# Mixture of experts: an inverse slot table by matrix products, rows gathered and scattered tile by tile in the expert loop, and 12 shared steps at the end

## The chip, the cores and the metric

The kernel runs as one program on 1 core of one Trainium2 chip. The metric is device time of a run in microseconds (us). TensorE is called PE, VectorE DVE, ScalarE ACT, GpSimd POOL and SyncE SP.

## What is computed

Two transformer layers over 2048 tokens (2 x 1024) of width 256, float32: a layer norm and attention (16 heads, position biases) and then a layer norm and a mixture of experts; again a layer norm and attention (latent keys and values, rope), and a layer norm and a mixture of experts. Each part is added to `x`. The mixture of experts, of which both layers have one:

```python
scores = jax.nn.softmax(t @ gate_w.T, axis=-1)
weights, indices = jax.lax.top_k(scores, TOP_K)      # 2 of 16 experts
for e in range(N_EXPERTS):
    w_e = jnp.sum(jnp.where(indices == e, weights, 0.0), axis=-1)
    y = y + _swiglu(t, w1[e], w3[e], w2[e]) * w_e[:, None]
z = _swiglu(t, sw1, sw3, sw2)                        # shared by all tokens
return (y + z).reshape(shape)
```

`_swiglu` is `(silu(t @ wa.T) * (t @ wb.T)) @ wo.T`; an expert is 176 wide, the shared part 352, which the kernel handles as two pieces of 176.

## The kernel before, in words

All engines run streams written by hand, ordered by semaphores. `X` (16 tiles of 128 tokens) stays in SBUF. The mixture of experts (`experts` of each engine, `route` of POOL) is a chain of **steps** q, one tile of 128 rows each: PE multiplies the rows by the first weights (`up`, L1441), ACT takes silu (L706), DVE multiplies the halves (`hidden`, L1009), PE transposes (`turn_h`, L1464), ACT copies (L718), PE multiplies by the second weights (`down`, L1477), and DVE takes the result out. Three steps overlap: in step q PE issues `up(q)`, `turn_h(q-1)`, `down(q-2)`. `turn_h(q)` waits for `hidden(q)`.

There are 32 shared steps (2 for each token tile; DVE adds the result to `X`, L1016) and 48 expert steps (`NTILE`; DVE copies the result to `ys`, L1090). Here 28 shared steps (`NSH`) come first, then the 48 expert steps, then 4 shared ones (`NTAIL`). I call the 28 the front, and what follows the expert steps the tail. `COUNT_AT` is 5.

While the front runs, DVE works out the top two experts of each token, and for each a **slot** in one of 48 tiles that hold rows of one expert each (L1071 to L1076, between the shared steps). POOL then scatters all rows of the normalised input `XN` to DRAM array `slots` (32 indirect DMAs, L556; the array was filled with zeros by one DMA during attention). When all 32 have landed, SP loads tile after tile (`xs`, L437), PE transposes it (`turn_x`, L1455), and after the step SP stores `ys` to `outs` (L444). When all 48 are stored, POOL gathers the two rows of each token (`yg`, 32 indirect DMAs, L563; buffers for 4 token tiles), and DVE adds them with their weights to `X` (`combine` of a token tile: two operations, L1123). In layer 0 DVE normalises each 4 token tiles right after (the layer norm of attention 1, L861 to L876, with a square root on ACT, L643); PE transposes the result (L1249) and computes a latent block for each 4 tiles (L1530). Then attention 1 begins (`absorb`, L1549). In layer 1 SP stores `X` to the output, 4 tiles at a time.

```python
for q in range(NSH):
    up(q, q % 2, None)
    if q == NSH - 1:
        pe.wait_ge(m["eid"], 1)
        pe.wait_ge(m["w_in"], 16 * 3)
        turn_x(0, 0, None)
    if q >= 1:
        turn_h(q - 1, 1 - q % 2)
    if q >= 2:
        down(q - 2, q % 2, None)
```

## Time and profile before

| | us |
|---|---|
| median of 3 runs | 2004.12 (1996.85 to 2005.5) |
| the profiled execution, its own time | 2001.28 |
| its span, first to last instruction | 1999.4 |

| engine | busy us | share of the span |
|---|---|---|
| PE, matmuls | 1710.6 | 86% |
| DVE | 1033.7 | 52% |
| ACT | 755.0 | 38% |
| POOL | 512.9 | 26% |

Mean granted clock of PE: 0.924 of 2.4 GHz. The chain of work that ended last is PE 63%, DVE 13%, issue 8%, DMA 7%, POOL 6%, ACT 2%; the scatter to `slots` (L556) has 3% of the span in it. The share of busy time averages over stages with different limits, so a stage is read by its timeline: what an engine's idle time before an instruction ended on. The mixture of experts of layer 0 runs from about 587 to 857 us, that of layer 1 from about 1729 to the end.

### The profile page before, as it was taken

To read this page: it belongs to the slowest core of one execution; us is meant where nothing else is said; L and a number is where in the kernel's file an instruction comes from. 1 tells how busy PE (TensorE), PEld (TensorE's weight loads), DVE (VectorE), ACT (ScalarE), POOL (GpSimd) and SP (SyncE) were. 2 spreads that over 40 slices of the span, in tenths; PEclk is the share of its full clock that TensorE was granted. 3 is DMA by queue.
4 is the path that set the end of the run, shared out by engine and by line. 5 is a ranking of instruction groups with operands and counts; after the bars stand their busy time and mean duration, and the time that the engine had idled before them with its cause. 6 is when DMAs were issued, how large, how long until landed. Compare 5 with 4: busy or idle time off the path is not lost.

```text
span 1999.4 us, 30561 instructions
## 1 busy us (share of the span) xinstructions
PE 1710.6 (86%) x9200; PEld 1130.1 (57%) x9201; DVE 1033.7 (52%) x2013; ACT 755.0 (38%) x1646; POOL 512.9 (26%) x504
## 2 busy tenths in 40 slices
PE   4888888898879899568899989998999996889991
PEld 3544454454567566335666656665666675666660
DVE  6655655665355222645656565656565652542223
ACT  1034333344422222126454545554555552222220
POOL 2000000000005000654535443534354530060006
PEclk9699999999959899769999999999999998699995
DMA  4233321233362222400210021001100101622224
GB/s 126 55 90 85 91 63 44 69 84 90 127 196 71 80 89 87 143 3 9 34 17 12 12 36 17 12 12 36 17 12 12 34 12 14 196 85 78 90 81 129
DMA packets 114528, 127.39 MB, mean 64 GB/s; under 512 B 52908, under 2 KB 98092, under 8 KB 113420
## 3 DMA queue, kind: packets, MB, share of 16 engines
q1 hardware_dynamic: 108268, 109.12, 21.3%
q0 software_dynamic: 6144, 16.79, 2.6%
q8 instruction: 65, 1.06, 0.3%
q14 instruction: 51, 0.42, 0.1%
HBM read 62.54 MB, written 29.49 MB: 46 GB/s over the span
## 4 chain that ended last, share of the span: by engine, by line
PE 63%; DVE 13%; issue 8%; DMA 7%; POOL 6%; ACT 2%; SPq 1%; DVEq 0%; ACTq 0%; POOLq 0%
PE PS L1441 8%; PE PS L1587 8%; PE PS L1477 6%; PE PS L1612 5%; PE PS L1599 5%; PE PS L1542 4%; PE PS L1270 4%; DVE MXP L908 3%; POOL slots L556 3%; PE PS L1562 3%; PE PS L1306 3%; PE PS L1290 3%; PE PS L1351 2%; DMA rows<-rc 2%; PE PS L1330 1%
## 5 line engine op out<-in xcount | busy, mean ns | idle before, releaser
L1150 DVE TENSOR_REDUCE mneg<-PS 128x1 f32<-128x128 f32 (+7 forms) x256 | 193.3, 756 | 251.1 <-PE PS L1590 248.7
L659 ACT ACTIVATE PT<-PS 128x1024 f32<-128x1024 f32 (+1 forms) x192 | 153.7, 809 | 220.7 <-PE PS L1294 132.1
L770 ACT ACTIVATE P<-PS,mneg 128x128 f32<-128x128 f32 (+7 forms) x256 | 189.7, 741 | 100.8 <-DVE mneg L1150 98.5
L908 DVE TENSOR_REDUCE MXP<-PS 128x4 f32<-128x512 f32 x288 | 188.9, 687 | 41.5 <-PE PS L1272 40.0
L1599 PE MATMUL PS<-ident,P 128*128 128x128 f32 x1152 | 177.7, 280 | 36.7 <-DVE PT L1157 29.1
L1270 PE MATMUL PS<-KS,QS 128*128 128x512 f32 (+3 forms) x384 | 154.4, 457 | 29.7 <-DVE MXP L908 17.9
L778 ACT ACTIVATE PT<-PS 128x512 f32<-128x512 f32 (+1 forms) x192 | 104.3, 543 | 192.7 <-PE PS L1599 191.7
L1477 PE MATMUL PS<-W,hT 88*128 (+1 forms) x640 | 170.4, 389 | 3.6 <-ACT hT L718 1.8
L1587 PE MATMUL PS<-KH,QH 128*128 128x512 f32 (+3 forms) x384 | 158.2, 467 | 12.0 <-issue 8.6
L706 ACT ACTIVATE sg<-PS 128x176 f32<-128x176 f32 x160 | 50.8, 318 | 302.9 <-PE PS L1441 302.9
L1542 PE MATMUL PS<-XT,WQ 128*128 128x512 f32 x256 | 136.0, 657 | 32.9 <-ACT r L756 22.2
L1599 PEld LDWEIGHTS PS<-ident,P 128*128 128x128 f32 x1152 | 126.1, 143 | 54.0 <-DVE PT L1157 35.8
L583 POOL TENSOR_TENSOR F<-r,rope 128x512 f32<-128x512 f32 x80 | 117.1, 1464 | 151.2 <-ACT r L756 151.2
L1009 DVE TENSOR_TENSOR hb<-sg,PS 128x176 f32<-128x176 f32 x160 | 54.0, 338 | 188.5 <-PE PS L1464 130.3
L1441 PE MATMUL PS<-W,xTs 128*128 x384 | 139.7, 487 | 9.2 <-issue 9.0
L563 POOL DMA_INDIRECT yg<-outs,slot x64 | 61.6, 963 | 327.1 <-DMA outs<-ys 308.1
L1612 PE MATMUL PS<-PT,CA 128*64 128x256 f32 (+1 forms) x1280 | 142.7, 365 | 0.8 <-DVE PT L1157 0.8
L1290 PE MATMUL PS<-QS,KS 128*128 128x512 f32 (+2 forms) x384 | 119.4, 397 | 12.9 <-DMA QS<-mh 12.6
L586 POOL TENSOR_TENSOR F<-F,r 128x512 f32<-128x512 f32 x80 | 103.0, 1288 | 86.2 <-DVE r L1143 85.2
L556 POOL DMA_INDIRECT slots<-XN,slot x64 | 62.4, 975 | 238.7 <-DVE slot L1076 219.8
L1477 PEld LDWEIGHTS PS<-W,hT 88*128 88x128 f32 x640 | 109.8, 191 | 22.2 <-issue 12.6
L1270 PEld LDWEIGHTS PS<-KS,QS 128*128 128x128 f32 x384 | 78.8, 207 | 74.3 <-DVE MXP L908 59.5
(159 smaller groups left out, 3027.7 us busy)
## 6 DMA issues: line engine op xcount, KB each, us to landing
W<-in_w_dram SPq DMA_DIRECT2D x6, 2816.0 KB
QS<-QKs SPq DMA_DIRECT2D x128, 128.0 KB, 2.4
KS<-QKs SPq DMA_DIRECT2D x128, 128.0 KB, 2.4
xs<-slots SPq DMA_DIRECT2D x96, 128.0 KB, 2.0
outs<-ys SPq DMA_DIRECT2D x96, 128.0 KB, 1.7
NB<-rows SPq DMA_DIRECT2D x128, 64.0 KB, 3.5
slots<-zeros SPq DMA_DIRECT2D x1, 6144.0 KB, 20.4
wqn<-in_wqn_dram SPq DMA_DIRECT2D x5, 512.0 KB, 4.5
```

The lines of the kernel that those rows point to most:

```text
L659: nc.scalar.activation(PT[:, s % 4, :, lo:QC], PS[:, 2 * (s % 2):2 * (s % 2) + 2, lo:QC], ACT.Exp, scale=0.25).then_inc(a0["probs"], 1)
L770: nc.scalar.activation(P1[:, s % 4, 0:unit_width(s)], scored, ACT.Exp, bias=mneg1[:, s % 4:s % 4 + 1], accum_out=sum1[:, j % 2, 2 * h + i: ...
L908: nc.vector.reduce_max(MXP[:, h, 4 * u:4 * u + 4], PS[:, 4 + i % 2, :].rearrange("p (b k) -> p b k", k=P), AXX).then_inc(a0["max_taken"], 1)
L1150: nc.vector.reduce_max(mneg1[:, s % 4:s % 4 + 1], scored, AXX, negate=True).then_inc(a1["maxed"], 1)
L1270: last = nc.tensor.matmul(out, QS[:, par, h, qt * P:(qt + 1) * P], KS[:, par, h, k0 * P:(k0 + blocks) * P], start=True, stop=not diag)
L1290: last = nc.tensor.matmul(PS[:, bank, wide(lo):QC], KS[:, par, h, kt * P:(kt + 1) * P], QS[:, par, h, qc * QC + wide(lo):(qc + 1) * QC], s ...
L1441: last = nc.tensor.matmul(PS[:, b, 0:2 * HID], x[kc], w[kc], start=(kc == 0), stop=(kc == 1))
L1477: last = nc.tensor.matmul(PS[:, 6 + b, 0:D], hT[:, b, half, :], w[half], start=(half == 0), stop=(half == 1))
L1542: last = nc.tensor.matmul(bank, WQ[:, heads + "ab".index(use[1]), kc, :], XT[:, kc, lo:lo + QC], start=(kc == 0), stop=(kc == 1))
L1587: nc.tensor.matmul(PS[:, bank, at:at + width], q[:, p, h, queries], k[:, b, k0:k0 + width], start=start, stop=(q is QL and bank != parts[- ...
L1599: last = nc.tensor.transpose(PS[:, 4 + t % 2, k * P:(k + 1) * P], P1[:, u % 4, (k0 + k) * P:(k0 + k + 1) * P], ident[:])
L1612: last = nc.tensor.matmul(psO[64 * h:64 * h + 64, lo:2 * P], CA[:, b * TB + kt, :], PT1[:, j % 2, h, kt, lo:2 * P], start=(kt == 0), stop= ...
```

## The change

- The slot of a token is turned round: a **table from slot to row**. DVE splits each slot into tile and row (L1089 to L1091 of the changed kernel), writes one-hot matrices `oneR` (128 x 16 x 128) and `owner` (128 x 16 x 48), and `Mv`, `owner` times the number of the token (constant table `numbers`) and times its weight. PE multiplies them (`invert`, 16 products of 128 x 128 by 128 x 96 for each of the two choices, in steps 11 and 12). DVE makes from the result, for each slot, the row to read, the row to write and the weight (`src_row`, `dst_row`, `wS`).
- SP stores `XN` as it is to `xrows`, one DMA of 2 MB. POOL gathers the rows of tile g+4 and scatters the result of tile g-2 in turn, with indirect DMAs, through the whole expert loop (96 in each layer, where there were 64). `ys` has 4 buffers, and DVE multiplies by the weight there (`ts` in place of a copy). DVE's loop is written out.
- The scattered rows lie in token order, so SP loads `yg` (8 buffers) by 16 plain DMAs of 256 KB, once all 48 tiles are stored. `combine` is two plain additions.
- `NTAIL` is 12 in place of 4, so the front has 20 shared steps. `combine(i)` stands at fixed places among the tail's steps.
- Every layer norm takes its inverse square root on DVE (a bit shift and three Newton steps) in place of ACT's square root.

```diff
-NTAIL = 4
+NTAIL = 12
...
+        xrows = [nc.dram_tensor(f"xrows{n}", [1 + T, D], F32, kind="Internal").ap() for n in range(2)]
+        yrows = [nc.dram_tensor(f"yrows{n}", [2 * T + NTILE * P, D], F32, kind="Internal").ap() for n in range(2)]
...
-            sp.dma_start(slots.rearrange("(g p) d -> p g d", p=P), zeros[:, None, :].to_broadcast([P, NTILE, D])).then_inc(zero_in, 16)
+            for n in range(2):
+                sp.dma_start(xrows[n][0:1, :], zeros[0:1, :]).then_inc(zero_in, 16)
...
-                def load(g, j):
...
-                def store(g, j):
...
-                sp.wait_ge(m["scattered"], 16 * 2 * NT)
...
+                sp.wait_ge(LN[1 + 2 * layer]["xn"], NT)
+                sp.dma_start(xrows[layer][1:1 + T, :].rearrange("(t p) d -> p t d", p=P), XN[:]).then_inc(m["xn_out"], 16)
+            def results(m, layer):
+                for b in range(4):
+                    sp.wait_ge(m[f"stored{b}"], 16 * NTILE // 4)
+                for i in range(NT):
+                    if i >= 8:
+                        sp.wait_ge(m["added"], 2 * (i - 7))
+                    rows = yrows[layer][0:2 * T, :].rearrange("(j t p) d -> t p j d", j=2, p=P)
+                    sp.dma_start(yg[:, i % 8], rows[i]).then_inc(got[i % 8], 16)
...
-            def route(m, after=None):
...
-                        nc.gpsimd.indirect_dma_start(slots, bass.IndirectOffsetOnAxis(slot[:, j, i:i + 1], 0), XN[:, i, :], None).then_inc(m["scattered"], 16)
...
-                        nc.gpsimd.indirect_dma_start(yg[:, i % 4, j, :], None, outs, bass.IndirectOffsetOnAxis(slot[:, j, i:i + 1], 0)).then_inc(m[f"got{i % 4}"], 16)
...
+            def route(m, layer):
+                def gather(g):
+                    nc.gpsimd.indirect_dma_start(xs[:, g % 4, :], None, xrows[layer], bass.IndirectOffsetOnAxis(src_row[:, g:g + 1], 0)).then_inc(m[f"xs{g % 4}"], 16)
+                def scatter(g):
+                    pool.wait_ge(m["y"], NSH + g + 1)
+                    nc.gpsimd.indirect_dma_start(yrows[layer], bass.IndirectOffsetOnAxis(dst_row[:, g:g + 1], 0), ys[:, g % 4, :], None).then_inc(m[f"stored{g % 4}"], 16)
+                pool.wait_ge(zero_in, 32)
+                pool.wait_ge(m["xn_out"], 16)
+                pool.wait_ge(m["ids"], 1)
+                for g in range(4):
+                    gather(g)
+                for g in range(NTILE):
+                    if g + 4 < NTILE:
+                        pool.wait_ge(m["t"], g + 1)
+                        gather(g + 4)
+                    if g >= 2:
+                        scatter(g - 2)
+                scatter(NTILE - 2)
+                scatter(NTILE - 1)
...
-                    act.wait_ge(ln["var"], g + 1)
-                    nc.scalar.activation(rs[:, 1, tiles], rs[:, 0, tiles], ACT.Sqrt).then_inc(ln["sd"], 1)
...
-                link(nc.vector.reciprocal(rs[:, 2, cols], rs[:, 1, cols]))
...
+                var, bits, t, y = rs[:, 0, cols], rsi[:, 0, cols], rs[:, 2, cols], rs[:, 1, cols]
+                link(nc.vector.tensor_scalar(var, mv[:, cols, 1], EPS, None, ALU.add))
+                link(nc.vector.tensor_scalar(bits, var.bitcast(I32), 1, None, ALU.logical_shift_right))
+                link(nc.vector.tensor_scalar(y.bitcast(I32), bits, -1.0, 1597463007.0, ALU.mult, ALU.add))
+                for _ in range(3):
+                    link(nc.vector.scalar_tensor_tensor(t, y, -0.5, y, ALU.mult, ALU.mult))
+                    link(nc.vector.tensor_tensor(t, t, var, ALU.mult))
+                    link(nc.vector.scalar_tensor_tensor(y, t, 1.5, y, ALU.add, ALU.mult))
...
-                    nc.vector.tensor_copy(slot[:, j, :], rt[:, 6 + j]).then_inc(m["slot"], 1)
+                    link(ts(gi[:, j], rt[:, 6 + j], 1.0 / P, -127.0 / 256, ALU.mult, ALU.add))
+                    link(nc.vector.tensor_copy(gf[:, j], gi[:, j]))
+                    link(nc.vector.scalar_tensor_tensor(rf[:, j], gf[:, j], -float(P), rt[:, 6 + j], ALU.mult, ALU.add))
+                    tt(oneR[:, j], rf[:, j, :, None].to_broadcast([P, NT, P]), small[:, None, SMALL - P:].to_broadcast([P, NT, P]), ALU.is_equal)
+                    here = owner[:].rearrange("p (t a) b -> p t (a b)", t=NT)
+                    link(tt(here, gf[:, j, :, None].to_broadcast([P, NT, NTILE]), small[:, None, SMALL - P:SMALL - P + NTILE].to_broadcast([P, NT, NTILE]), ALU.is_equal))
+                    tt(Mv[:, j, :, 0:NTILE], here, numbers[:, NT * j:NT * j + NT, None].to_broadcast([P, NT, NTILE]), ALU.mult)
+                    tt(Mv[:, j, :, NTILE:], here, rt[:, 2 + j, :, None].to_broadcast([P, NT, NTILE]), ALU.mult).then_inc(m["inv_in"], 1)
+                    dve.wait_ge(m["inv_in"], j + 1)
...
+                dve.wait_ge(m["inv"], 1)
+                number = PS[:, 2, 0:NTILE]
+                link(ts(far[:, 0], number, T + 0.5, None, ALU.is_gt))
+                link(ts(far[:, 1], number, 0.0, None, ALU.is_equal))
+                link(tt(far[:, 1], far[:, 1], numbers[:, 2 * NT:], ALU.mult))
+                nc.vector.scalar_tensor_tensor(src_row[:], far[:, 0], -float(T), number, ALU.mult, ALU.add)
+                nc.vector.scalar_tensor_tensor(dst_row[:], number, -1.0, far[:, 1], ALU.add, ALU.add)
+                nc.vector.tensor_copy(wS[:], PS[:, 2, NTILE:2 * NTILE]).then_inc(m["ids"], 1)
+                dve.wait_ge(m["ids"], 1)
+                def tile_out(q):
+                    g = q - NSH
                     dve.wait_ge(m["d"], q + 1)
...
-                    nc.vector.tensor_copy(ys[:, b, :], PS[:, 6 + b, 0:D]).then_inc(m["y"], 1)
...
+                    if g >= 4:
+                        dve.wait_ge(m[f"stored{g % 4}"], 16 * (g // 4))
+                    ts(ys[:, g % 4, :], PS[:, 6 + q % 2, 0:D], wS[:, g:g + 1], None, ALU.mult).then_inc(m["y"], 1)
+                def out(q):
+                    if NSH <= q < NSH + NTILE:
+                        tile_out(q)
                     else:
...
-                with dve.Fori(0, NTILE // 2 - 2) as k:
...
-                    dve.wait_ge(m[f"got{i % 4}"], 32 * (i // 4 + 1))
+                        shared_out(q)
+                def combine(i):
+                    dve.wait_ge(m["y"], (2 * i if 2 * i < NSH else 2 * i + NTILE) + 2)
+                    dve.wait_ge(got[i % 8], 16 * (NT // 8 * layer + i // 8 + 1))
                     for j in range(2):
                         if j:
                             dve.wait_ge(m["added"], 2 * i + 1)
-                        nc.vector.scalar_tensor_tensor(X[:, i, :], yg[:, i % 4, j, :], rt[:, 2 + j, i:i + 1], X[:, i, :], ALU.mult, ALU.add).then_inc(m["added"], 1)
+                        tt(X[:, i, :], X[:, i, :], yg[:, i % 8, j, :], ALU.add).then_inc(m["added"], 1)
                     if next_norm and i % 4 == 3:
                         dve.wait_ge(m["added"], 2 * i + 2)
                         layer_norm(next_norm, i // 4, 4)
+                for q in range(COUNT_AT + 8, NSH):
+                    shared(q)
+                for q in range(NSH, STEPS + 2):
+                    if q < STEPS:
+                        hidden(q, q % 2)
+                    out(q - 2)
+                    for i in range(NT):
+                        behind = max(3 + i * (NTAIL - 2) // NT, 2 * i - NSH + 3)
+                        if q == NSH + NTILE + behind:
+                            combine(i)
...
+                def invert(j):
+                    pe.wait_ge(m["inv_in"], j + 1)
+                    for i in range(NT):
+                        last = nc.tensor.matmul(PS[:, 2, 0:2 * NTILE], oneR[:, j, i, :], Mv[:, j, i, :], start=(j == 0 and i == 0), stop=(j == 1 and i == NT - 1))
+                    if j:
+                        last.then_inc(m["inv"], 1)
...
+                    if q in (COUNT_AT + 6, COUNT_AT + 7):
+                        invert(q - COUNT_AT - 6)
```

Where the instructions stand, first **DVE in the front**, at the slots of the first choice. Before:

```order
L1074 TENSOR_TENSOR R<-R 128x256
L1075 TENSOR_REDUCE rt<-R 128x16
L1076 CAST slot<-rt 128x16
L1009 TENSOR_TENSOR hb<-sg,PS 128x176
L1016 TENSOR_TENSOR X<-X,PS 128x256
```

Changed:

```order
L1087 TENSOR_TENSOR R<-R 128x256
L1088 TENSOR_REDUCE rt<-R 128x16
L1089 TENSOR_SCALAR gi<-rt 128x16
L1090 CAST gf<-gi 128x16
L1091 SCALAR_TENSOR_TENSOR rf<-gf,rt 128x16
L1092 TENSOR_TENSOR oneR<-rf,small 128x2048
L1094 TENSOR_TENSOR owner<-gf,small 128x768
L1095 TENSOR_TENSOR Mv<-owner,numbers 128x16x48
L1096 TENSOR_TENSOR Mv<-owner,rt 128x16x48
L1022 TENSOR_TENSOR hb<-sg,PS 128x176
L1029 TENSOR_TENSOR X<-X,PS 128x256
```

One small operation became seven, four of them over 768 to 2048 columns, ahead of the shared step 10 (`hb`); the same stands ahead of step 11 for the second choice.

**DVE in the tail of layer 0**, changed, from the last `hb` before the first combines to the next step behind the first layer norm (only its ends are shown in full):

```order
L1022 TENSOR_TENSOR hb<-sg,PS 128x176
L1029 TENSOR_TENSOR X<-X,PS 128x256
L1136 TENSOR_TENSOR X<-X,yg 128x256 x4
L1022 TENSOR_TENSOR hb<-sg,PS 128x176
L1029 TENSOR_TENSOR X<-X,PS 128x256
L1136 TENSOR_TENSOR X<-X,yg 128x256 x4
L875 BN_STATS stats<-X 128x6 x4
L878 BN_AGGR mv<-stats 128x2 x4
L881 TENSOR_SCALAR rs<-mv 128x4
L882 TENSOR_SCALAR rsi<-rs 128x4
L883 TENSOR_SCALAR rs<-rsi 128x4
L885 SCALAR_TENSOR_TENSOR rs<-rs 128x4
```

Before, all shared steps of the tail but one addition pair stood ahead of the combines; now 8 of them stand behind combines and layer norms.

## Rows read from the trace of the kernel before

**Rows 1.** Windows: busy us of each engine, granted clock, DMA share
```profile
core 0: us, PE busy (x) PEld busy (x) DVE busy (x) ACT busy (x) POOL busy (x), PEclk, DMA share, GB/s
...
664.00:800.00 136.00, 130.00 (x561) 85.58 (x560) 35.49 (x93) 40.08 (x139) 0.00 (x0) 1.00 0.26 84
...
1943.00:1999.00 56.00, 11.89 (x55) 8.75 (x53) 20.12 (x44) 3.19 (x11) 30.49 (x32) 0.62 0.40 121
```

**Rows 2.** Timeline of PE, layer 0: start, us, what, [idle, releaser]
```profile
612.70 1.35 PE L1441 MATMUL PS<-W,XT 128*128 128x352 f32 x4
...
649.02 1.35 PE L1441 MATMUL PS<-W,XT 128*128 128x352 f32 x4
658.29 0.66 PE L1455 MATMUL PS<-ident,xs 128*128 128x128 f32 x2 [7.92 <-DMA xs<-slots]
...
660.88 2.29 PE L1441 MATMUL PS<-W,xTs 128*128 x4
...
664.31 1.35 PE L1441 MATMUL PS<-W,xTs 128*128 x4
```

**Rows 3.** Timeline of POOL, layer 0: last scatter, a gather
```profile
653.65 0.97 POOL L556 DMA_INDIRECT slots<-XN,slot  x1 [0.30 <-issue]
...
830.23 1.14 POOL L563 DMA_INDIRECT yg<-outs,slot  x1 [0.31 <-issue]
```

**Rows 4.** Timeline of PE, layer 1: step 11, first expert, first tail step
```profile
1755.50 1.35 PE L1441 MATMUL PS<-W,XT 128*128 128x352 f32 x4
...
1803.44 2.55 PE L1441 MATMUL PS<-W,xTs 128*128 x4
...
1943.70 1.35 PE L1441 MATMUL PS<-W,XT 128*128 128x352 f32 x4
```

**Rows 5.** Timeline of DVE, layer 0: operations of 16, 176 and 768 columns
```profile
606.63 0.17 DVE L1061 TENSOR_SCALAR tl<-carry 128x16 f32<-128x16 f32 x1
...
612.87 0.33 DVE L1009 TENSOR_TENSOR hb<-sg,PS 128x176 f32<-128x176 f32 x1
...
615.51 0.95 DVE L1079 TENSOR_TENSOR owner<-tl,small 128x768 f32<-128x768 f32 x1
```

**Rows 6.** Timeline of PE, layer 0, gate matmuls, then transposes
```profile
569.57 1.73 PE L1412 MATMUL PS<-gw,XT 128*128 128x16 f32 x8
571.14 1.09 PE L1249 MATMUL PS<-ident,XN 128*128 128x128 f32 x4
```

**Rows 7.** Timeline of DVE: tail layer norm, layer 0; last combine, layer 1
```profile
822.80 1.40 DVE L861 BATCH_NORM_STATS2 stats<-X 128x6 f32<-128x256 f32 x4
...
824.66 0.18 DVE L866 TENSOR_SCALAR rs<-mv 128x4 f32<-128x4 f32 x1
...
826.33 1.46 DVE L876 TENSOR_SCALAR XN<-X,mv,rs 128x256 f32<-128x256 f32 x4
827.72 3.77 DVE L1123 SCALAR_TENSOR_TENSOR X<-yg,rt,X 128x256 f32<-128x256 f32 x8
...
1993.02 1.00 DVE L1123 SCALAR_TENSOR_TENSOR X<-yg,rt,X 128x256 f32<-128x256 f32 x2 [1.39 <-DMA yg<-outs,slot]
```

**Rows 8.** Timeline of PE, layer 0, first tail step to attention 1
```profile
800.92 1.35 PE L1441 MATMUL PS<-W,XT 128*128 128x352 f32 x4
...
856.18 1.97 PE L1249 MATMUL PS<-ident,XN 128*128 128x128 f32 x8 [3.91 <-DVE XN L876]
858.88 3.65 PE L1530 MATMUL PS<-XT,wc 128*64 128x512 f32 x4 [0.73 <-issue]
...
862.46 3.68 PE L1549 MATMUL PS<-wkT,wqn 128*128 128x64 f32 x16
```

**Rows 9.** Issues of DMAs: KB each, median us to landing
```profile
xs<-slots SPq DMA_DIRECT2D x48, 128.0 KB, 2.0
...
slots<-XN,slot POOLq DMA_INDIRECT x32, 2.4
...
slots<-zeros SPq DMA_DIRECT2D x1, 6144.0 KB, 20.4
```

More of the change, by code:

```diff
@@ L147 @@
 NTILE = 48
+SMALL = 16 + 16 * 16 + NTILE * 16 + P
 NE = 18
@@ L192, in build @@
         ones = sb("ones", [P, P])
-        small = sb("small", [P, 16 + 256 + NTILE * 16])
+        small = sb("small", [P, SMALL])
+        numbers = sb("numbers", [P, 2 * NT + NTILE])
         zeros = sb("zeros", [P, D])
@@ L303, in build @@
         pool_ready = sem("pool_ready")
-        LN = [{k: sem(f"ln{n}_{k}") for k in ("var", "sd", "xn", "t", "xt")} for n in range(4)]
+        LN = [{k: sem(f"ln{n}_{k}") for k in ("xn", "t", "xt")} for n in range(4)]
         v_ready = sem("v_ready"); v_taken = sem("v_taken"); bo_added = sem("bo_added")
@@ L312, in build @@
         moe = [{k: sem(f"m{n}_{k}") for k in (
[L313 to L315 removed]
+            "w_in", "gate_in", "shared_in", "logits", "shifted", "exps", "onehot", "counted", "eid", "inv_in", "inv", "ids", "xn_out",
+            "u", "sg", "h", "ht", "hT", "d", "y", "t", "xT", "xs0", "xs1", "xs2", "xs3", "stored0", "stored1", "stored2", "stored3",
+            "added")} for n in range(2)]
+        got = [sem(f"moe_got{i}") for i in range(8)]
         a1 = {k: sem("a1_" + k) for k in (
@@ L377, in _ @@
             sp.dma_start(before[:], A["c_before"]).then_inc(const_in, 16)
-            sp.dma_start(small[:], A["c_small"].to_broadcast([P, 16 + 256 + NTILE * 16])).then_inc(const_in, 16)
+            sp.dma_start(small[:], A["c_small"].to_broadcast([P, SMALL])).then_inc(const_in, 16)
+            sp.dma_start(numbers[:], A["c_numbers"]).then_inc(const_in, 16)
             sp.dma_start(bvb[:], A["bv"].to_broadcast([P, D])).then_inc(w_in, 16)
@@ L996, in _, with experts @@
                     add_out(8, "end", use, 1, 1)
-            def experts(m, n, next_norm=None):
+            def experts(m, layer, next_norm=None):
                 def bc(a):
@@ L1083, in experts @@
                 nc.vector.tensor_copy(eid[:], eidf[:]).then_inc(m["eid"], 1)
-                def tile_out(q, b):
-                    dve.wait_ge(m["d"], q + 1)
-                    if not isinstance(q, int) or q >= NSH + 2:
-                        dve.wait_ge(m[f"stored{b}"], 16 * ((q - NSH) // 2) if isinstance(q, int) else stored)
-                    nc.vector.tensor_copy(ys[:, b, :], PS[:, 6 + b, 0:D]).then_inc(m["y"], 1)
-                for q in range(COUNT_AT + 8, NSH):
-                    shared(q)
@@ L1094, in experts @@
-                for q in range(NSH, NSH + 4):
-                    hidden(q, q % 2)
-                    if q < NSH + 2:
-                        shared_out(q - 2)
-                    else:
-                        tile_out(q - 2, q % 2)
-                with dve.Fori(0, NTILE // 2 - 2) as k:
-                    for j in range(2):
-                        q = NSH + 4 + 2 * k + j
-                        hidden(q, j)
-                        stored = 16 * k + 16
-                        tile_out(q - 2, j)
```

90 lines of the change are left out of this document (27 added, 63 removed).

## The prediction

> **What bounds the kernel now.** I read the windows first. In the expert loop PE has matmuls in flight for 130 of 136 us at a granted clock of 1.00, DVE is busy for 35 of them and POOL for none; in the last 56 us PE is busy for 12 and POOL for 30 [rows 1]. So the loops belong to PE, and what can be won lies around them. The timeline of PE shows the first place: behind the last shared step of the front it is idle for 7.92 us until the first rows arrive, and its next steps run at the lower clock (`up` 2.29 us instead of 1.35) [rows 2]. The rows are late because POOL issues 32 scatters one by one, 0.97 us each and 0.30 between them, the last at 653.65 [rows 3]. The second place is the tail. From the first tail step at 800.92 to attention 1 at 862.46 pass 61.5 us [rows 8], and from 1943.70 to the end of the span, 1999.4, 55.7 us [rows 4]: 32 gathers at the same 1.25 us pace the combines. In layer 1 nothing else is left at the end; in layer 0 DVE has the layer norms besides.
>
> I call S the start of the first tail step. 16 shared steps from 612.70 to 649.02 give 2.27 us a step [rows 2].
>
> **The change, part by part.**
>
> *Front.* Eight shared steps leave it and come back in the tail. Step 20, now the first expert step, would follow step 11 after 9 x 2.27 = 20.4 us. On PE's path come:
> - The products: 32 in a layer, each two records (eight gate records are four products). Eight gate records take 571.14 - 569.57 = 1.57 us, 0.20 each, though only 16 columns stream [rows 6]; the load of 128 weight columns sets that. With 96 columns I take 0.21: 64 x 0.21 = 13.4 us. Below, 0.20; above, the 0.34 of a record of 352 columns (1.35 us for four) [rows 2], 21.6 us.
> - DVE ahead of step 10: three small operations at 0.2 each, and between 176 and 768 columns an operation grows from 0.33 to 0.95 us, 1.05 ns a column [rows 5], so 2.3 us for 2048 columns, and three of 768 at 0.98: 0.6 + 2.3 + 2.9 = 5.8, less the cast that goes (0.2). Before, `hidden(10)` was done at 613.2 [rows 5], and PE asked for it when `up(11)` had been issued, near 613.9 [rows 2]; 5.6 later it is 618.8 and, with the semaphore, 619.1, so PE now stands for 5.2 us. Below, 3, if PE's own steps are late by then; above, 8, if operations with repeated columns run slower than rows 5 say. The second choice costs DVE as much again, but PE is then in the first half of the products (6.7 us) and waits for nothing.
> - The first transposes, 0.4.
>
> The rows are early now: the table is ready after the last product, with six DVE operations on 48 columns (0.2 each), some 25 us behind step 11, the step 20 at 39; a gather needs 3 us. The store of `XN` (2 MB; 6 MB of 1 KB rows took 20.4 us [rows 9]) is done before. So layer 0 starts its experts at 612.70 + 20.4 + 13.4 + 5.2 + 0.4 = 652.1 instead of 660.88 [rows 2], and layer 1 at 1794.9 instead of 1803.44 [rows 4]: 8.8 and 8.5. The slow first steps behind the old idle time are won as well (3.43 us to the next step, 2.9 in the mean), but the new gap of 5.2 us may cool PE too. I take 0.5 off each: **-16.3**.
>
> *Expert loop.* POOL has two DMAs a tile: 2 x 1.27 = 2.54 us, or 2.9 if both come behind a wait like the one of 1.14 + 0.31 [rows 3]. A tile takes PE (800.92 - 660.88)/48 = 2.92. The gather of tile g+4 goes out about 3 tiles ahead of its use, and lands 2.4 us after issue like the scatters [rows 9]; `ys` has 4 buffers. Hidden: **0**, with PE as its cover; per 0.1 us that the pair exceeds 2.92, 9.6 us are lost over both layers. The bytes a tile are as before. The multiplication in `ts` costs what the copy did.
>
> *Tail of layer 1.* The last expert result comes out in the third step behind S, by my count of the three overlapping parts at 2 x 2.27 + 0.7 = 5.2 us. Its scatter lands 2.4 later [rows 9], SP's first load of 256 KB (128 KB took 2.0 [rows 9]) some 3 more: the first combine at S + 11. DVE then has 16 combines at 0.9 (two additions at 0.45; a multiply-add was 0.47 [rows 7]), 8 shared steps at 0.8 and the last two additions, 0.9: 21.7, so S + 33. PE's own pace gives 12 x 2.27 + 4 = S + 31. The output follows as before, 1999.4 - 1994.0 = 5.4 [rows 7]: S + 38.4 instead of S + 55.7: **-17.3**. The loads, 256 KB at 300 KB a us, keep ahead of DVE.
>
> *Tail of layer 0.* Here DVE has four layer norms too. One took 827.72 - 822.80 = 4.92 us, 1.67 of it from L866 to L876 [rows 7]; 12 small operations at 0.2 make 2.4, so 5.7 now. From S + 11: 14.4 + 6.4 + 0.9 + 4 x 5.7 = 44.5, the last `XN` at S + 55.5; it was at S + 55.9. So DVE wins nothing, for it carries 8 shared steps more. And PE: its last step needs `hidden` of step 59 of the tail count, behind 13 combines and 3 layer norms, S + 46; it is free at S + 47.5, and only then begins the transposes and latent blocks that it used to do in DVE's gaps. A group of four tiles takes 862.46 - 856.18 = 6.3 us at the lower clock (the latent block alone 3.65) [rows 8], about 4.4 at the higher. Four groups: attention 1 begins at S + 65 to S + 73, and I take S + 69.5, for the PE was half idle before: **+8** against 61.5. Bounds 0 (all hidden) and +12.
>
> *Layer norm at the start.* Four groups in a row on DVE, 0.9 more each without ACT between, and POOL's and DVE's next work waits for the last: **+3.5**. In front of both mixtures of experts the first group comes 0.9 later, and the second no longer waits behind ACT's copies: 0. The table loads of ACT that go lay in its idle time; the zero fill of 6 MB too.
>
> **Sum**: -16.3 - 17.3 + 8 + 3.5 = -22.1 on the profiled execution's 2001.28: 1979. The median of the runs is 0.1% above that execution, so I leave it there.
>
> One rule speaks for another sum. The gate records stream 16 columns in 0.20 us at the clock of the front [rows 6]. The Trainium skill, "TensorE: Matmul & The Clock Gate", section "Back-to-back issue gap", gives some 81 ns a matmul for a steady stream with 128 columns and a weight load each. By that rule the products would cost 64 x 0.081 = 5.2 us a layer and the kernel would take about 1963. The page's figure is measured for bf16, the records here are float32, and they contradict it; so the rule is a rival and not the sum.
>
> **The rivals.**
> - *Cheap tail or cheap products (1963).* PE finds its gaps in the tail of layer 0 and the higher clock, so that term is 0 instead of +8; or the products take 5.2 us a layer, -16. For the first speaks that only 27 of the tail's 47 us on PE are steps; against it that the order of PE is fixed, and the transposes stand behind the last step. The page's rule above belongs here.
> - *POOL paces the loop (slower).* The waits of the two DMAs add up: each waits for PE or DVE, then issues. The point is a pair of 2.92 us; at 3.15 the gain is gone, at 3.25 the kernel is 0.5% slower, and with 0.3 us more at each wait (3.5 us) the loops take 96 x 0.58 = 56 us more: 2035. For it speak 2.54 to 2.9 us in a slot of 2.92; against it that once POOL is behind, its waits have passed and cost nothing.
> - *The gain is used up (no change, 1997).* Products at 0.34 a record (+16 in both layers), or the tail of layer 0 at +12 with stalls of 8 us in the front and a cold PE behind each.
> - *The change does not do what it says (2004).* The rows would still be late, for instance because the store of `XN` hangs behind the weight loads on SP's queue. Its cover is 25 us and more, so I give it no chance of its own.
>
> **How the numbers follow.** A measurement of this kernel tells 0.5%, 10 us, from no change. Forecast (1970 to 1992): 0.62. Cheap tail or products: 0.16. POOL as pace: 0.12, a quarter of it still within 0.5%. Used up: 0.10, most of it within 0.5%. Faster: 0.62 + 0.16 + 0.02 = 0.80; same 0.11; slower 0.09. The range reaches from 1960, the cheap cases, to 2006, where the used-up cases lie.
>
> **What would show it.** No idle time over 1 us of PE ahead of the first expert step, but some 5 us ahead of the transpose of step 10; 64 records of the products at about 0.21; POOL at 85 to 90% in the loops, tiles at 2.9 us; in the tail of layer 1 combines without waits for DMA and the end near S + 38; in the tail of layer 0 DVE busy throughout from S + 11, and attention 1 later behind S than before. It is wrong if tiles take over 3.0 us, if the first `yg` is later than S + 14, or if the tail of layer 0 is the shorter one.

## The result, and the profile after

The changed kernel takes 1940.47 us (1936.69 to 1943.57, 4 runs) against 2003.92 before: a ratio of 0.969 (95% interval 0.966 to 0.972). 1979 (1960 to 2006) was forecast, so it is faster as said, but by 63 us instead of 22. The profiled execution took 1942.26 us with a span of 1940.4, 59.0 less than before. By the starts of PE's first instruction at each place:

| stretch | before | after | difference | forecast |
|---|---|---|---|---|
| start to the first transposes ahead of experts, layer 0 | 565.19 | 573.38 | +8.2 | +3.5 |
| from there to the first expert step, layer 0 | 95.69 | 81.03 | -14.7 | |
| the same, layer 1 | 96.09 | 80.87 | -15.2 | both -16.3 |
| first expert step to first tail step, layer 0 | 140.04 | 127.05 | -13.0 | |
| the same, layer 1 | 140.26 | 127.52 | -12.7 | both 0 |
| tail of layer 0, to attention 1 | 61.54 | 64.85 | +3.3 | +8 |
| attention 1, to the transposes ahead of experts | 844.89 | 850.27 | +5.4 | 0 |
| tail of layer 1, to the end of the span | 55.7 | 35.4 | -20.3 | -17.3 |

The two loops, for which no change was forecast, hold 25.7 us.

Timeline of PE in the front of layer 0, changed kernel (`up` L1472, `turn_h` L1495, `down` L1508, products L1454; answers [rows 2]):

```profile
618.89 1.35 PE L1472 MATMUL PS<-W,XT 128*128 128x352 f32 x4
...
625.05 0.65 PE L1495 MATMUL PS<-ident,hb 128*88 128x128 f32 x2 [4.82 <-DVE hb L1022]
625.50 1.91 PE L1508 MATMUL PS<-W,hT 88*128 88x256 f32 x4
627.20 5.39 PE L1454 MATMUL PS<-Mv,oneR 128*128 128x96 f32 x32
632.43 1.38 PE L1472 MATMUL PS<-W,XT 128*128 128x352 f32 x4
...
634.73 3.71 PE L1454 MATMUL PS<-Mv,oneR 128*128 128x96 f32 x32
638.27 1.38 PE L1472 MATMUL PS<-W,XT 128*128 128x352 f32 x4
...
654.41 1.35 PE L1472 MATMUL PS<-W,xTs 128*128 x4
```

And DVE, what stands ahead of `hb` of step 10 (answers [rows 5]):

```profile
619.60 2.29 DVE L1092 TENSOR_TENSOR oneR<-rf,small 128x2048 f32<-128x2048 f32 x1
621.81 0.95 DVE L1094 TENSOR_TENSOR owner<-gf,small 128x768 f32<-128x768 f32 x1
622.80 0.96 DVE L1095 TENSOR_TENSOR Mv<-owner,numbers 128x768 f32<-128x768 f32 x1
623.67 0.95 DVE L1096 TENSOR_TENSOR Mv<-owner,rt 128x768 f32<-128x768 f32 x1
624.66 0.34 DVE L1022 TENSOR_TENSOR hb<-sg,PS 128x176 f32<-128x176 f32 x1
```

DVE is as slow as forecast and PE stands 4.82 us for it. Behind the gap the clock is down: `down` takes 1.91 instead of 1.03, the first 32 records 5.23 on the path, the second 32 3.54. The first expert step now follows without a gap, and the next after 2.49, where the slow 3.43 was [rows 2].

The tails: PE in layer 0, DVE's last `XN` there, then DVE in layer 1 (answers [rows 8] and [rows 7]).

```profile
781.46 1.35 PE L1472 MATMUL PS<-W,XT 128*128 128x352 f32 x4
...
829.93 1.04 PE L1272 MATMUL PS<-ident,XN 128*128 128x128 f32 x8
...
842.60 1.09 PE L1272 MATMUL PS<-ident,XN 128*128 128x128 f32 x8
844.48 1.90 PE L1563 MATMUL PS<-XT,wc 128*64 128x512 f32 x4 [0.79 <-issue]
846.31 2.00 PE L1582 MATMUL PS<-wkT,wqn 128*128 128x64 f32 x16
```

```profile
835.95 1.38 DVE L889 TENSOR_SCALAR XN<-X,mv,rs 128x256 f32<-128x256 f32 x4
```

```profile
1915.84 0.88 DVE L1136 TENSOR_TENSOR X<-X,yg 128x256 f32<-128x256 f32 x2 [1.17 <-DMA yg<-yrows]
...
1936.13 0.88 DVE L1136 TENSOR_TENSOR X<-X,yg 128x256 f32<-128x256 f32 x2
```

In layer 0 PE's last shared work ends at S + 48.5 (829.93 - 781.46) and four groups follow in 16.4 us; DVE's last `XN` ends at 837.33, S + 55.9, so PE sets the end. The first of the four groups takes 5.2 us, with a wait of 2.30 in it that the profile puts down to the load of attention 1's weights (`wvT`); the other three take 3.7 to 3.8. In layer 1 the first combine starts at S + 10.9 and the last ends at S + 32.0 (S = 1904.97), without a wait for DMA behind the second.

### The profile page after: what moved, and what is told of

The parts are those of the page before. It is cut to its first block, busy times and chain, and to the rows that moved or that the text cites. A ratio compares the mean times of both kernels' runs of the same rounds, so it can differ in the third digit from the quotient of the medians.

```text
span 1940.4 us, 30099 instructions
## 1 busy us (share of the span) xinstructions
PE 1710.0 (88%) x9328; PEld 1146.3 (59%) x9329; DVE 1068.5 (55%) x2121; ACT 744.2 (38%) x1628; POOL 576.5 (30%) x568
## 4 chain that ended last, share of the span: by engine, by line
PE 66%; DVE 14%; DMA 8%; issue 6%; POOL 2%; SPq 2%; ACT 1%; DVEq 0%; ACTq 0%; POOLq 0%
PE PS L1472 10%; PE PS L1620 7%; PE PS L1508 7%; PE PS L1645 5%; PE PS L1632 5%; PE PS L1575 5%; DMA rows<-rc 4%; PE PS L1293 4%; DVE MXP L921 3%; PE PS L1595 3%; PE PS L1329 3%; PE PS L1313 3%; PE PS L1374 2%; PE PS L1495 2%; PE PS L1353 2%
## 5 line engine op out<-in xcount | busy, mean ns | idle before, releaser
L1632 PE MATMUL PS<-ident,P 128*128 128x128 f32 x1152 | 177.3, 280 | 31.7 <-DVE PT L1180 24.2
L563 POOL DMA_INDIRECT xs<-xrows,src_row x96 | 93.1, 970 | 307.7 <-DVE wS L1113 257.9
L1508 PE MATMUL PS<-W,hT 88*128 (+1 forms) x640 | 168.5, 387 | 0.0
L1632 PEld LDWEIGHTS PS<-ident,P 128*128 128x128 f32 x1152 | 125.8, 143 | 49.0 <-DVE PT L1180 30.9
L1472 PE MATMUL PS<-W,xTs 128*128 x384 | 135.2, 474 | 5.8 <-issue 5.8
L545 POOL COPY VS<-V 128x64 f32 (+1 forms) x64 | 12.6, 247 | 411.3 <-PE PS L1329 383.5
L614 POOL TENSOR_TENSOR oN<-oR,NB 128x256 f32<-128x256 f32 x64 | 46.7, 730 | 239.2 <-DMA NB<-rows 204.0
```

The lines of the kernel that those rows point to most:

```text
L1472: last = nc.tensor.matmul(PS[:, b, 0:2 * HID], x[kc], w[kc], start=(kc == 0), stop=(kc == 1))
L1508: last = nc.tensor.matmul(PS[:, 6 + b, 0:D], hT[:, b, half, :], w[half], start=(half == 0), stop=(half == 1))
L1632: last = nc.tensor.transpose(PS[:, 4 + t % 2, k * P:(k + 1) * P], P1[:, u % 4, (k0 + k) * P:(k0 + k + 1) * P], ident[:])
```

## Where the loops' 25.7 us were

A tile now takes 2.65 us in the mean (127.05 / 48) instead of 2.92. PE's own instructions are the same. From start to start of `up` (timeline of PE), four steps of its loop took 3.54, 2.70, 2.59 and 2.97 before (starts at 704.88, 708.42, 711.12, 713.71 and 716.68), the first of them over the loop's end (its jump back to the start of its body); now 2.95, 2.64, 2.59 and 2.59 (704.50 to 715.27). The timeline of all engines for one step of each kernel; before:

```profile
701.93 1.45 PE L1441 MATMUL PS<-W,xTs 128*128 x4
702.12 0.42 DVE L1090 COPY ys<-PS 128x256 f32<-128x256 f32 x1 [0.53 <-PE PS L1477]
702.72 0.35 SPq L444 DMA_DIRECT2D outs<-ys  x1
...
703.71 0.34 SPq L437 DMA_DIRECT2D xs<-slots  x1
...
705.87 0.14 PEld L1455 LDWEIGHTS PS<-ident,xs 128*128 128x128 f32 x1
...
708.42 1.45 PE L1441 MATMUL PS<-W,xTs 128*128 x4 [0.50 <-issue]
```

Changed:

```profile
701.55 0.97 POOL L563 DMA_INDIRECT xs<-xrows,src_row  x1 [0.30 <-issue]
...
702.16 0.48 DVE L1121 TENSOR_SCALAR ys<-PS,wS 128x256 f32<-128x256 f32 x1 [0.62 <-PE PS L1508]
...
708.44 0.14 PEld L1486 LDWEIGHTS PS<-ident,xs 128*128 128x128 f32 x1
```

`up` at 701.93 is that of tile q. Before, SP stored the result of tile q-3 (702.72, right behind DVE's copy at 702.12) and only then loaded tile q+2 (703.71). 2.0 us to landing [rows 9] make 705.71, and the transposes of that tile load their weights at 705.87. The rows came at the moment of need. By this reading PE takes its instructions in order, so while it stood for the rows it got no further with the instructions behind, and the gaps appear later, ahead of `down` and of the next `up`, put down to "issue" and not to a DMA. Changed, POOL's gather of a tile (701.55) goes out 6.9 us ahead of its weight load (708.44).

It is not this one tile alone. From the issue of a tile's load to the weight load of its transposes pass 2.1 to 3.3 us before (layer 0, tiles 10 to 40), and 6.8 to 7.0 changed; a load lands 2.0 us behind its issue, a gather 2.8.

That is a reading; the runs test it.

## The experiments

The ratios are to the kernel before on the same chip. Loops are layer 0 and 1 of one profiled execution.

| run | loops, us | median, us | ratio to before (95%) |
|---|---|---|---|
| before | 140.0, 140.3 | 2003.92 | |
| changed | 127.1, 127.5 | 1940.47 | 0.969 (0.966 to 0.972) |
| e1 | 140.1, 139.2 | 2000.29 | 0.999 (0.996 to 1.002) |
| e2 | 133.0, 137.0 | 1988.19 | 0.995 (0.992 to 0.997) |
| e3 | 138.8, 135.3 | 1993.66 | 0.996 (0.993 to 0.999) |
| e5 | 130.3, 128.9 | 1981.31 | 0.990 (0.986 to 0.994) |
| e11 | 130.4, 128.7 | 1979.45 | 0.990 (0.986 to 0.993) |
| e13 | 129.1, 128.3 | 1988.64 | 0.989 (0.986 to 0.992) |
| e14 | 119.6, 120.3 | 1979.03 | 0.981 (0.978 to 0.984) |
| e6 | 175.7, 178.0 | 2038.34 | 1.020 (1.016 to 1.024) |
| e4 | 121.1, 121.9 | 1925.18 | 0.963 (0.957 to 0.969) |
| e7 | 127.1, 127.5 | 1935.5 | 0.968 (0.964 to 0.972) |
| e8 | 127.6, 127.6 | 1937.77 | 0.969 (0.965 to 0.973) |
| e9 | 127.7, 127.5 | 1921.52 | 0.961 (0.959 to 0.964) |
| e10 | 121.2, 121.8 | 1921.07 | 0.962 (0.959 to 0.965) |
| e12 | 121.1, 122.5 | 1908.17 | 0.955 (0.951 to 0.958) |

**e1, e2, e3: one loop of the kernel before written out**, DVE's, SP's, PE's (e2 also waits for `t` there, as the loop did). e1:

```diff
-                with dve.Fori(0, NTILE // 2 - 2) as k:
+                for k in range(NTILE // 2 - 2):
```

e2:

```diff
-                with sp.Fori(0, NTILE // 4 - 1) as k:
+                for k in range(NTILE // 4 - 1):
```

e3 has the edit that is shown at e4.

> The kernel before, with DVE's loop over the expert steps written out (24 steps of two became constants); nothing else. In the changed kernel the 48 expert tiles took 127.1 us a layer (first expert step 654.41, first tail step 781.46), before 140.0; the shift of DVE, written out, is one of three things that differ there. Theory 1 (DVE's loop with its register waits and its branch hands `hb` and `ys` over late, and PE stands for it): the loop falls to 127 to 130 us in both layers and the kernel to about 1978 to 1982. Theory 2 (SP's loop of loads and stores is what PE waits for): no change, 2003. Theory 3 (PE's own loop end costs, whatever the others do): no change, 2003.

> The kernel before, with SP's loop of tile loads and stores written out, nothing else. Theory 2 (SP's loop, its register addresses and its branch, makes rows or buffers late): loops of 127 to 130 us a layer instead of 140, kernel 1978 to 1982. Theory 1 (DVE's loop) and theory 3 (PE's own): loops stay at 140, kernel 2003.

> The kernel before, with PE's loop over the expert steps written out, nothing else. Theory 3 (PE's loop end: 3.54 us for the step behind it against 2.6 for the others, ten times a layer, and 2.97 for the step before it): every tile at 2.5 to 2.65 us, loop 120 to 127 us, kernel 1963 to 1978. Theory 1 (PE waits for DVE): the steps stay at 2.9 in the mean, only the 0.5 us of idle time before every fourth step goes, at most 10 us in both layers: 1993 or more. Theory 2 (SP): the same as theory 1.

e1 changed nothing: theory 1 fell. e2 gave 7.1 and 3.2 us, e3 1.3 and 4.9, each less than either theory that named it. In e3 some steps took 2.49 to 2.6 and others 3.0 to 4.1 us, though PE had no loop end left, so something outside PE held it. In e2 SP's load follows its store after 0.04 us (store 701.03 for 0.32, load 701.39). Before, 0.64 us pass behind SP's loop end, as at 702.72 and 703.71, and 0.19 to 0.30 at the other three of four tiles: rows 0.15 to 0.6 us earlier. That pointed to the rows.

**e5: the kernel before, loads ahead of stores.**

```diff
-                with sp.Fori(0, NTILE // 4 - 1) as k:
+                for g in range(4):
+                    load(g + 4, g)
+                    if g >= 2:
+                        store(g - 2, g % 2)
+                with sp.Fori(0, NTILE // 4 - 2) as k:
                     for j in range(4):
-                        load(4 * k + 4 + j, j)
-                        store(4 * k + j, j % 2)
...
+                        load(4 * k + 8 + j, j)
+                        store(4 * k + 2 + j, j % 2)
...
```

> The kernel before, with one thing moved: SP issues the load of tile g+4 ahead of the store of tile g-2 instead of ahead of the store of tile g, with the same loop length and the same buffers, so a load no longer stands behind a store that waits for a result three steps away; all loops stay loops. Theory 4 (in the kernel before, the rows of a tile land at the moment when PE wants to transpose them: load issued at 703.71, 2.0 to land, weight load of the transpose at 705.87; what went in the changed kernel is this wait): the loop falls from 140 to 127 to 128 us in both layers, kernel by 24 to 26 us to about 1977. Rival (the loop's ends of SP, ACT and PE add up, whatever the order): no change of the loops beyond 2 us each, kernel 1999 to 2003.

Measured: 9.7 and 11.4 us less, 21.1 of the 25.7, from the place of a DMA issue alone, and not quite the 127 to 128 that were expected. A load now goes out 7.6 to 8.1 us ahead of its weight load. The rival (2 us each) fell.

**e6: the changed kernel, gathers behind the results again.**

```diff
+                pool.wait_ge(m["t"], 1)
+                gather(4)
                 for g in range(NTILE):
-                    if g + 4 < NTILE:
-                        pool.wait_ge(m["t"], g + 1)
-                        gather(g + 4)
-                    if g >= 2:
-                        scatter(g - 2)
-                scatter(NTILE - 2)
-                scatter(NTILE - 1)
+                    scatter(g)
+                    if g + 5 < NTILE:
+                        pool.wait_ge(m["t"], g + 2)
+                        gather(g + 5)
```

> The changed kernel with one thing moved: POOL gathers the rows of tile g+5 behind the scatter of tile g, the order that SP had before, instead of tile g+4 ahead of the scatter of g-2. Theory 4 (lateness of rows): the wait comes back, 127 us a layer become 140 or more, since an indirect gather takes longer to issue and to land (0.97 and 2.4) than SP's load (0.34 and 2.0), kernel 1966 to 1990. Rival (fewer loops on other engines are what helps): loops stay at 127 to 129, kernel 1940 to 1944.

The direction held, the size did not: 3.66 us a tile (175.74 / 48). The chain result, scatter, gather, landing, transposes, result closes over five tiles, and a scatter of 0.99, a gap of 0.30 and a gather of 0.97 stand in it where SP needed 0.35 and 0.34. From a result to the weight load of the tile five on pass 4.8 us of DMAs (0.28 to the scatter, 0.99, 0.30, and 3.24 from the gather's start, in the mean of tiles 10 to 39), and from there 14.0 to that tile's own result: 18.8 for five tiles. PE's largest waits in that loop (`down` L1507, `turn_x` L1485, `up` L1471; 660 to 820 us), by line: us, times, longest:

```profile
PE PS L1507 <- issue: 9.5, 22, 0.5
PE PS L1485 <- DMA xs<-xrows,src_row: 8.7, 13, 1.2
PE PS L1471 <- issue: 4.9, 9, 0.7
```

Even here, where a gather's start is only 2.7 to 3.9 us ahead of the weight load, the DMA gets 8.7 us and "issue" 14.4. So e5 and e6, one taking the wait out of the old kernel and one putting it into the new, show the cause of the 21.1 us.

**e11, e13: what was left.** e5 with DVE's loop written out as well (e11), then SP's too (e13).

> The kernel before with SP's loads ahead of its stores (loops of 130.3 and 128.9 us) and DVE's loop written out as well. 2 to 3 us a layer are still open against the 127.1 and 127.5 of the changed kernel; 1.0 of it is the first expert step at the lower clock (3.47 against 2.49). Theory: the rest is DVE's loop (a few tenths at its branch, hidden as long as rows were late): loops 129 and 128, the step behind PE's loop end 2.95 instead of 3.06. Rival (SP's own loop): no change, 130 and 129.

> The kernel before, SP's loads ahead of its stores, and the loops of DVE and SP both written out. If SP's loop holds what is left, the loops come to 128.0 (layer 0) and 128.2 (layer 1), which is the changed kernel's 127.1 and 127.5 plus 1.0 and 0.7 for a first step at the lower clock. If not, they stay at 130.4 and 128.8, and the rest belongs to something that only the changed kernel has.

e11 gave nothing. (The medians of e13 and e14 are from a chip on which the kernel before took 2014.83, so their ratios are what compares.) In e13 the loop of layer 0 lies between the two outcomes that were named, that of layer 1 at the lower; the step behind PE's loop end in layer 0 fell from 3.06 to 2.96, which is the changed kernel's 2.95. The first expert step takes 3.88 and 3.69 in e13, at the lower clock, against 2.49; without that difference its loops are 127.7 and 127.1. Counted in the order of the runs, the 25.7 us are thus SP's order (21.1), SP's loop (1.8, from e5 to e13) and the slow first step behind the old idle time (3.88 and 3.69 in e13 against 2.49: 2.6); 0.2 is left. The share of SP's loop is small beside the 0.7 us a layer by which the loops of like kernels differ.

**e4, e14: PE's loop written out**, in the changed kernel and in e5.

```diff
-                with pe.Fori(0, NTILE // 4 - 2) as k:
-                    for j in range(4):
...
-                for g in range(NTILE - 4, NTILE):
+                for g in range(4, NTILE):
```

> The changed kernel, with PE's loop over the expert steps written out, nothing else. Its tiles take 2.65 us in the mean: 2.96 for the step behind the loop's end, 2.54 to 2.64 for the others. If the loop's end is PE's own cost, tiles fall to 2.5 to 2.6 and the kernel by 2 x 40 x 0.1 = 8 us to about 1932. But POOL's pair of DMAs takes 2.54 us a tile: if POOL is then the pace, tiles stand at 2.57 and the gain is 6 to 8 us as well, with waits for DMA in front of the transposes of `xs`. If PE waits for DVE or ACT (ACT's loop is still one), no change: 1940.

> The kernel before, SP's loads ahead of its stores, and PE's loop written out. With the rows late, writing out PE's loop gave 1.3 and 4.9 us. If lateness hid the price of the loop end, it now gives the 5.7 to 5.9 a layer that it gave in the changed kernel: loops of 124 to 125 and 123, kernel about 1968. If it gives 1.3 and 4.9 again: 129 and 124.

e4 gave 5.9 and 5.6 us, e14 10.7 and 8.6: all its steps take 2.48 or 2.49 behind the first. The same edit had given 1.3 and 4.9 with the rows late (e3), so one wait hid the other's price. In e14, 0.6 of the 10.7 is a faster first step; more came than the 5.7 to 5.9 that were expected, while its median stayed at 1979, since attention 1 took 866 us in it (last section). Windows of e14, e4 and the changed kernel over the same 112 us:

```profile
core 0: us, PE busy (x) PEld busy (x) DVE busy (x) ACT busy (x) POOL busy (x), PEclk, DMA share, GB/s
664.00:776.00 112.00, 112.00 (x542) 85.67 (x541) 34.37 (x91) 39.13 (x135) 0.00 (x0) 1.00 0.32 101
```

```profile
core 0: us, PE busy (x) PEld busy (x) DVE busy (x) ACT busy (x) POOL busy (x), PEclk, DMA share, GB/s
664.00:776.00 112.00, 111.89 (x534) 82.66 (x533) 36.30 (x89) 38.76 (x134) 83.89 (x86) 1.00 0.33 100
```

```profile
core 0: us, PE busy (x) PEld busy (x) DVE busy (x) ACT busy (x) POOL busy (x), PEclk, DMA share, GB/s
664.00:776.00 112.00, 109.30 (x504) 76.52 (x503) 34.20 (x84) 36.17 (x126) 81.13 (x83) 1.00 0.33 97
```

With POOL idle PE starts 542 matmuls, with POOL in the loop 534. e4 is slower than e14 by 1.5 and 1.6 us a layer, though its first step is the faster one. That POOL's pair (0.99 + 0.30 + 0.97 + 0.30 = 2.56) sets it is likely, as a pair is longer than PE's 2.49: in e4 POOL issues from 700 to 730 us without any wait beyond its gaps of 0.30, and a gather's lead over its weight load shrinks, in the end from 6.1 us at tile 7 to 4.6 at tile 31. But 4.6 us is still more than the 2.8 to landing, so how POOL's pace reaches PE is open; no run took POOL's DMAs out of the written-out loop alone.

**e7: the first layer norm's square root back on ACT.** (The one in the tail can't go back: there DVE would wait for ACT, which stands behind PE, which waits for DVE's next step.)

```diff
-                var, bits, t, y = rs[:, 0, cols], rsi[:, 0, cols], rs[:, 2, cols], rs[:, 1, cols]
...
+                if ln is LN[0]:
+                    nc.vector.tensor_scalar(rs[:, 0, cols], mv[:, cols, 1], EPS, None, ALU.add).then_inc(ln_var, 1)
...
+                    dve.wait_ge(ln_sd, norms["dve"])
...
```

(In e7, e10 and e12 `ids` also shares the semaphore `eid`; the loops of e7 are those of the changed kernel.)

> The changed kernel, with the layer norm at the start (its four groups) taking the square root on ACT again as before; the other layer norms stay as changed. By the traces the four groups came at 4.66 us each before and at 5.53 now, and the first x-projections behind them ran at the lower clock for 1.7 us longer; attention 0 began 5.8 us later. Theory: all of that comes from the 12 small operations, so attention 0 begins near 59 again instead of 64.8, and the kernel takes 1935. Rival (the longer constants and the later weights of SP's queue make it late): attention 0 stays near 64, kernel 1940.

Attention 0 begins at 59.25, where it was 64.77 in the changed kernel and 58.94 before: the rival fell. The median of 1935.5 is as expected, though the ratios, 0.968 and 0.969, don't tell the two kernels apart.

**e8: 8 steps at the end.**

```diff
-NTAIL = 12
+NTAIL = 8
```

> The changed kernel with 8 shared steps at the end instead of 12, so 24 in the front. My sum says that DVE paces the tail of layer 0 (its last XN some 55 us behind the first tail step, carrying the shared steps, the combines and the layer norms) and PE's late work is added to it. If that holds, four steps less (4 x 2.27 = 9.1 us of PE, 3.2 us of DVE) shorten the tail of layer 0 by 3 to 6 us and that of layer 1 by 3 to 9, and lengthen each front by 9.1: kernel 1943 to 1952. Rival (PE and the fill time of the first results pace both tails, so steps in them are free as long as PE has a gap): tails shorten by nothing, kernel 1940 + 18 = 1958. A third: the tails shorten by the full 9 us each, kernel 1940.

The tail of layer 0 took 55.74 instead of 64.85, the full 9.1 of the third outcome; that of layer 1 30.9 instead of 35.4, as in the first; the fronts 91.72 and 90.93, 10.7 and 10.1 more. "DVE paces the tail of layer 0" fell: its last `XN` came only 5.5 us sooner (S + 50.4), and the end followed PE, whose last shared work ended 10.6 us sooner (S + 37.9). By these stretches the move costs 7 us over both layers, while the medians, 1937.8 and 1940.5, don't tell the two apart.

**e9: DVE's work on the table in seven pieces** between steps 10 to 17, products behind steps 15 and 17, 10 steps at the end.

```diff
-                    shared(COUNT_AT + 5 + j)
+                slot(0)
+                shared(COUNT_AT + 5)
+                one(0, 0, NT // 2)
+                shared(COUNT_AT + 6)
+                one(0, NT // 2, NT // 2)
+                shared(COUNT_AT + 7)
...
-                    if q in (COUNT_AT + 6, COUNT_AT + 7):
+                    if q in (COUNT_AT + 10, COUNT_AT + 12):
```

> The changed kernel with DVE's work on the table (two times 7 operations, 5.8 us each) laid in seven pieces between the shared steps 10 to 17 instead of two pieces ahead of steps 10 and 11; the products stand behind steps 15 and 17, and 10 shared steps are at the end instead of 12, so that the rows are ready in time. A front then holds two shared steps more (4.5 us). Theory (DVE's build, not the products, makes PE stand, and the clock falls with it: 4.82 us idle, then 0.9 us for the slow `down` and 1.7 for 32 products at 0.168 instead of 0.116): the idle time falls to under 2 us in pieces, the products run at 0.116 twice, so from first transposes to first expert step 81 + 4.5 - 5 to 6 = 80 us a layer, kernel 1931 to 1936 with the tails 4.5 us shorter in layer 0. Rival (DVE's total of 11.6 us has to pass somewhere, and PE waits the same 5 to 7 us in smaller pieces): 85.5 us a layer, kernel 1940.

Timeline of PE in its front:

```profile
627.23 1.35 PE L1490 MATMUL PS<-W,XT 128*128 128x352 f32 x4
628.42 0.38 PE L1513 MATMUL PS<-ident,hb 128*88 128x128 f32 x2
628.63 1.03 PE L1526 MATMUL PS<-W,hT 88*128 88x256 f32 x4
629.50 3.71 PE L1472 MATMUL PS<-Mv,oneR 128*128 128x96 f32 x32
633.04 1.38 PE L1490 MATMUL PS<-W,XT 128*128 128x352 f32 x4
...
637.61 3.71 PE L1472 MATMUL PS<-Mv,oneR 128*128 128x96 f32 x32
641.16 1.38 PE L1490 MATMUL PS<-W,XT 128*128 128x352 f32 x4
```

No gap is left, the clock stays at 1.00 and both halves of the products run at the fast pace. The stretches take 78.44 and 77.82 us, 2.6 and 3.1 less than in the changed kernel with two steps (4.5) more in them, so 7.1 and 7.6 less for the same work. The rival fell. Of the 20.4 us by which the span is shorter, 12.9 lie in the fronts and tails that the edit touches and 6.7 in attention 1, which it doesn't.

**e10, e12: together.** e10 is e4 and e7; e12 adds e9.

> The changed kernel with PE's expert loop written out and the square root of the first layer norm on ACT: two edits that alone gave 15 and 5 us. If they are independent: 1920. If POOL's pair of DMAs (2.54 to 2.57 us) paces the loop once PE has no loop end: the same, since it did so in the run alone. Rival: 1925, where one gain contains the other.

> All that the runs so far recommend, in one kernel: PE's expert loop written out, the first layer norm's square root on ACT, DVE's work on the table in pieces, 10 shared steps at the end. If the gains add up: 1920 less what the pieces gave in the run beside it (4 to 9): 1911 to 1916. If the pieces give nothing: 1920.

1921.1 and 1908.2, where 1920 and 1911 to 1916 were expected: the gains add up. e12 is the fastest kernel of the study, 4.5% below the kernel before, where the change alone is 3.1% below.

## Why the prediction was wrong

The direction, the fronts' and tails' mechanisms held. The step that failed is the first one, "So the loops belong to PE", and with it "Hidden: **0**, with PE as its cover": PE was waiting for rows, and taking them earlier gave 21.1 us (e5). With the loops' 25.7 us in it the sum would have come to 1953. The other terms miss by 13.6, 4.7 and 3.0 us one way (fronts, tail of layer 0, tail of layer 1) and by 4.7 and 5.4 the other (start, attention 1).

- **Expert loop, 0 against -25.7.** The views read were PE's busy time (130 of 136 us) and the mean of 2.92 a tile. Both hid a wait of PE's queue. The same timeline had the unhindered step in it: the second and third expert steps of the kernel before took 2.49 each. 48 x (2.92 - 2.49) = 21 us a layer were to be explained, and "issue" was their only trace. PE's own waits show little of it: 4.7 us ahead of L1441 and 0.4 ahead of L1477 in 664 to 800 us. The weight loads' waits in the same stretch show it:

```profile
PEld PS L1441 <- issue: 19.0, 43, 1.0
PEld PS L1455 <- issue: 7.1, 46, 0.2
PEld PS L1477 <- issue: 6.1, 21, 0.7
```

  In e14 only the middle one is left (7.0 us in 664 to 776). Over 664 to 776 us the first and third are 21.3 us before, 14.9 in e5 and 12.1 in the changed kernel, so what is left in those two is in the main the price of PE's loop, which e14 no longer has. That loads would go out three tiles ahead was counted as cover for the new gathers, and never asked of the old loads.
- **Products, 13.4 against 8.8 a layer.** They were sized by eight gate records of 0.20 [rows 6], said to be "the load of 128 weight columns". Those records (569.57 to 571.14) ran at the lower clock, 0.50, and not "at the clock of the front", whose steps have 0.99 in 591 to 600:

```profile
core 0: us, PE busy (x) PEld busy (x) DVE busy (x) ACT busy (x) POOL busy (x), PEclk, DMA share, GB/s
565.00:571.00 6.00, 5.81 (x28) 5.61 (x29) 5.42 (x24) 1.79 (x3) 0.00 (x0) 0.50 0.99 395
571.00:580.00 9.00, 7.85 (x39) 7.74 (x39) 3.55 (x13) 1.89 (x4) 0.00 (x0) 0.50 0.94 380
```

  At the higher one 32 records take 3.54 us on the path, 0.111 each; behind the gap 5.23. The Trainium skill, "TensorE: Matmul & The Clock Gate", section "Back-to-back issue gap", has 81 ns: 5.2 us a layer where e9 has 7.1 (2 x 3.54), so the trace lies between the rule and the row that was taken, and nearer to the rule. That row was no evidence against the rule, as it was read at the lower clock.
- **DVE ahead of step 10: right.** 5.2 forecast, 4.82 measured; 2.3 for the 2048 columns, measured 2.29. The slower clock behind it was named and left in the margin of 0.5; it costs 0.3 (`turn_h`), 0.9 (`down`) and 1.7 (the first 32 records, 5.23 instead of 3.54).
- **Fronts in all, -16.3 against -29.9.** From `up` of step 11 to the first expert step pass 35.5 us (618.89 to 654.41) instead of the 39.4 of the sum: products -4.6, gap -0.4, slow `turn_h` and `down` +1.1. Another 2.0 are gone ahead of step 2 (24.2 us from the first transposes, 26.2 before): PE no longer waits 1.15 us for the second group of the layer norm, and `up` of the first two steps takes 4.23 instead of 4.91. The sum had that at 0 ("the second no longer waits").
- **Tail of layer 0, +8 against +3.3.** The chain was right: DVE's last `XN` at S + 55.9 (55.5 forecast), PE free at S + 48.5 (47.5). Three of the four groups take 3.7 to 3.8 at the higher clock, and the first 5.2 with its wait for weights, 4.1 in the mean; 5.5 was taken, between the two clocks. So a tail where DVE "wins nothing" is paced by what PE does afterwards; e8 confirms it.
- **Tail of layer 1, -17.3 against -20.3.** First combine S + 10.9 (11), last addition S + 32.0 (33), then 3.4 to the end of the span instead of 5.4.
- **Start, +3.5 against +8.2.** A group of the layer norm comes 0.87 later (0.9 forecast). What was missed is its effect on the clock: PE idles longer and its projections run slower (granted clock 0.77 in 28 to 50 us, 0.84 in the same work before). Attention 0 begins 5.8 later, and e7 gives it back. Of the other 2.4, 0.9 is the layer norm ahead of the experts, where PE waits 7.48 us for the first `XN` instead of 6.62; the sum had named these 0.9 and counted them as 0. The remaining 1.5 lie in attention 0, and the stretch up to the transposes varies as much (506.4 to 508.6) among the kernels that have this layer norm.
- **The rival in which POOL paces the loop** (2035) did not happen: a pair takes 2.56 and a tile 2.65. The sign "POOL at 85 to 90%" was mis-stated: its records are busy for 81 of 112 us, and the gaps of 0.30 between them for most of the rest. e6 shows a loop in which the waits of the two DMAs do add up.

## What to carry to other kernels

Compare a loop's mean step with its shortest one before calling an engine the bound: here matmuls in flight for 95% of the time hid 15% of the step, and the wait for a DMA appeared two instructions later as "issue", most of it on the weight loads (PEld) and not on the matmuls. On a queue that both loads and stores, put the load of a later tile ahead of the store that waits for a result. Size a new instruction only from a row at the same granted clock.
